# A graph network on one core: the order of the first loads, row statistics by fifths, and where edge unpacking is done

## The chip, the cores and the metric

One core of a Trainium2 chip. The metric is the device time of one execution in microseconds (us), the median of several runs.

## The reference

Two layers over a graph of 6250 nodes with 128 features and 206250 edges sorted by `dst`:

```python
def reference(x, src, dst, edge_type, W0, b0, W_msg, b_msg, emb, W_ih, W_hh, b_ih, b_hh):
    h = relu(layernorm(x))
    norm = clip(degree(src), 1) ** -0.5
    x = x + relu(segment_sum((h * norm)[src], dst)) @ W0.T + b0
    h = relu(layernorm(x))
    messages = segment_sum(h[src] @ W_msg.T + b_msg + emb[edge_type], dst)
    return x + gru_cell(messages, h, W_ih, W_hh, b_ih, b_hh)
```

## The kernel before

The nodes are split into 25 chunks of 250 (125 windows of two nodes). VectorE first finds where each window's edges begin: it counts the `dst` heads, a first gather brings candidates, and a second one brings the edges, which it unpacks into keys. TensorE turns the keys and ScalarE copies them out (`mch`, `mch_s`). For each chunk VectorE then makes one-hots in five batches of 25 windows, with three slots for them; TensorE multiplies them into adjacency counts, and ScalarE evacuates these in 16 units of 8 windows. From chunk 1 on, TensorE also multiplies the counts of the chunk before by the node table of layer 0. That table needs mean and variance of every row of x, which ScalarE takes as 50 sums and 50 squares between its evacuations of chunk 0. VectorE unpacks edges for three chunks at a time, one step behind each batch of every third chunk. Layer 1 reloads the adjacency and runs the gates.

Of the kernel before, what the change touches and what calls it, by code (L numbers as in the profile page):

```python
# [13 lines left out]
BLOCKS = N // LO  # L14
# [15 lines left out]
BATCH = 25  # L30
# [20 lines left out]
PARTS = [(0, 13), (13, 26), (26, 38), (38, BLOCKS)]  # L51
TBATCH = 10
ON_ACT = 2
JUNK = 6

SEMAPHORES = """
heads_in weights_in emb_rows_in dst_in x_in0 x_in1 x_in2 x_in3 x_in4 ends_set ends_in
# [61 lines left out]
def gnn(nc, x, edges, dst, dst_heads, w0t, b0, wmt, bm, emb, wiht, whht, bih, bhh, out):  # L119
# [3 lines left out]
    def sem(name):  # L123
        return sems[name]

    def sb(name, shape, dt):
        return ctx.enter_context(nc.sbuf_tensor(name, shape, dt))
# [4 lines left out]
    with ctx:  # L132
# [84 lines left out]
        h1s = sb("h1s", [128, CB, D], F32)  # L217
        aggr = sb("aggr", [128, CH], F32)
        hst = sb("hst", [128, CH], F32)
        junk = sb("junk", [128, JUNK, D], F16)  # L220

# [122 lines left out]
        def load_x(eng, k):  # L346
            for rows in (slice(0, 112), slice(112, LO)):
                eng.dma_start(x_sb[rows, k * XB:(k + 1) * XB, :], x_v[rows, k * XB:(k + 1) * XB, :])\
                   .then_inc(sem(f"x_in{k}"), 16)

        def sync_prepare(sp):
            sp.dma_start(heads_i[:, :], dst_heads).then_inc(sem("heads_in"), 16)
            for to, a in ((wm_sb[:, :], wmt), (bm_sb[:, :], bm.partition_broadcast(128)), (embs[:, :], emb),
                          (b0_sb[:, :], b0.partition_broadcast(128)), (bg_i[:, :], bih), (bg_h[:, :], bhh)):
                sp.dma_start(to, a).then_inc(sem("weights_in"), 16)
            sp.dma_start(emb_sb.rearrange("p t f -> p (t f)"), emb.rearrange("t f -> (t f)").partition_broadcast(128))\
              .then_inc(sem("emb_rows_in"), 16)
            sp.wait_ge(sem("cand_in0"), 16)
            load_x(sp, 1)
            sp.wait_ge(sem("ends_set"), 1)  # L360
            sp.wait_ge(sem("run_i"), 1)
            sp.dma_start(run0[0:LO - 1, CHUNKS:CHUNKS + 1], run0[1:LO, 0:1], allow_slow_non_contiguous=True)\
              .then_inc(sem("ends_in"), 16)
            sp.wait_ge(sem("runs_in0"), 16)
            for k in range(2, XP):
                load_x(sp, k)
            for to, a in ((w0_sb, w0t), (wih_sb, wiht), (whh_sb, whht)):
                sp.dma_start(to[:, :], a).then_inc(sem("later_in"), 16)
            sp.wait_ge(sem("scaled"), 1)
            for k in range(TA):  # L370
                sp.dma_start(tabv[1][LO + k:LO + k + 1, 0:TB, :, :], embh[TB * k:TB * (k + 1), :, :])\
                  .then_inc(sem("emb_in"), 16)
# [194 lines left out]
        def unpack(v, ch, g, n):  # L567
            for _ in unpack_steps(v, ch, g, n):
                pass
# [156 lines left out]

        def vector_build(v, ch):
            for c in range(CHUNKS):
                steps = iter(())
                if c % AHEAD == 1 and c + 2 < CHUNKS:  # L730
                    steps = unpack_steps(v, ch, c + 2, min(AHEAD, CHUNKS - c - 2))
                for b in range(BATCHES):
                    onehots(v, ch, c, b)
                    if c != 1:
                        next(steps, None)
                    if c == 0:
                        if b == 1:
                            search_runs(v, ch, 2)
                        if b == 2:
                            unpack(v, ch, 1, 2)  # L740
                        if b == 3:
                            search_runs(v, ch, 3)
                        if b == 4:
                            for m in range(4):
                                search_odd(v, ch, m)
                            search_runs(v, ch, 4)
                    if c == 1:
                        if b == 0:
                            search_odd(v, ch, 4)
                            search_runs(v, ch, 5)  # L750
                            search_odd(v, ch, 5)
                            scale_rows(v, ch)
                            rows_vector(v, ch, 2)
                        if b >= 1:
                            split_rows(v, ch, b - 1)
                        if b == 3:
                            rows_vector(v, ch, 3)
                    if c >= 2 and b == 2:
                        post0_x_vector(v, ch, c - 2)
                    if c >= 2 and b == 4:  # L760
                        post0_norm_vector(v, ch, c - 2)
                if c == 1:
                    rows_vector(v, ch, 4)
                    split_rows(v, ch, 4)
                    ch.wait()
                for _ in steps:
                    pass
            post0_x_vector(v, ch, CHUNKS - 2)
            post0_norm_vector(v, ch, CHUNKS - 2)

# [98 lines left out]
        def turn_scalar(act, g):  # L869
            for _ in turn_scalar_steps(act, g):  # L870
                pass
# [18 lines left out]

        def square(act, b):
            positive(act, sem("var0"), b - JUNK + 1)
            act.activation(junk[P, b % JUNK, :], x_sb[P, b, :], ACT.Square, bias=nmean[P, b:b + 1],  # L893
                           accum_out=xvar[P, b:b + 1]).then_inc(sem("var0"), 1)

        def scaled_row(act, b):
# [53 lines left out]
        def row_sums(act, k):  # L950
            act.wait_ge(sem(f"x_in{k}"), 32)
            for b in range(k * XB, (k + 1) * XB):
                positive(act, sem("sums0"), b - JUNK + 1)
                act.activation(junk[P, b % JUNK, :], x_sb[P, b, :], ACT.Copy, accum_out=xsum[P, b:b + 1])\
                   .then_inc(sem("sums0"), 1)

        def scalar_main(act):
            load_x(act, 0)
            row_sums(act, 0)
            act.wait_ge(sem("sq_sum"), 1)  # L960
            act.activation(gsc[:, :], psB, ACT.Sqrt).then_inc(sem("wm_norm"), 1)
            turn_scalar(act, 0)
            row_sums(act, 1)
            for c in range(CHUNKS):
                if c == 1:
                    act.wait_ge(sem("a_square"), 1)
                    act.activation(a0[P, :], a0[P, :], ACT.Sqrt).then_inc(sem("a_root"), 1)
                    act.wait_ge(sem("scale0"), 1)
                    for b in range(ON_ACT * TBATCH):
                        scaled_row(act, b)  # L970
                if c >= 2:
                    post0_aggr_scalar(act, c - 2)
                steps = turn_scalar_steps(act, c + 1) if c + 1 < CHUNKS else iter(())
                for u in range(UNITS):
                    evacuate(act, c, u)
                    if c == 0 and u == 13:
                        for _ in steps:
                            pass
                    if c and 2 <= u <= 6:
                        next(steps, None)  # L980
                    if c == 0:
                        if 1 <= u <= 3:
                            row_sums(act, u + 1)
                        if u == 4:
                            act.wait_ge(sem("sums0"), BLOCKS)
                            act.activation(nmean[P, :], xsum[P, :], ACT.Copy, scale=-1.0 / D).then_inc(sem("mean0"), 1)
                            act.wait_ge(sem("mean0"), 1)
                        if u >= 5:
                            for b in range(5 * (u - 5), min(5 * (u - 4), BLOCKS)):
                                square(act, b)  # L990
                    if c >= 2:
                        if u == 0 and c >= 3:
                            post0_low_scalar(act, c - 3)
                        if u == 5:
                            post0_std_scalar(act, c - 2)
                        if u == 8:
                            post0_h1_waits(act, c - 2)
                            post0_h1_half(act, c - 2, 0)
                        if u == 9:
                            post0_h1_half(act, c - 2, 1)  # L1000
                        if u == 11:
                            post0_hst_scalar(act, c - 2)
                        if u == 13:
                            post0_high_scalar(act, c - 2)
            post0_low_scalar(act, CHUNKS - 3)
            post0_scalar(act, CHUNKS - 2)
# [107 lines left out]
        def tensor_build(pe):  # L1114
            for c in range(CHUNKS):
                sent = 0
                for w in range(CHWIN):
                    build_window(pe, c, w)
                    if c == 0 and w == 4 * BATCH - 1:
                        turn_tensor(pe, 1)  # L1120
                    if c and w == UNIT and c + 1 < CHUNKS:
                        turn_tensor(pe, c + 1)
# [450 lines left out]
```

## Time and profile before

| | |
|---|---|
| time, median of 3 runs | 997.35 us (994.53 to 997.53) |
| profiled execution | 993.72 us, span 991.9 us |
| TensorE matmul busy | 852.4 us, 86% |
| VectorE busy | 808.3 us, 81% |
| ScalarE busy | 515.5 us, 52% |
| GpSimd busy | 74.4 us, 8% |

Busy time is summed over the whole span. The build of the 25 chunks takes about the first 620 us of it, layer 1 the rest. Between 200 and 300 us VectorE is busy for 96.8 us and TensorE for 93.1. Two activations that follow each other overlap by about a tenth of a microsecond, so durations of single instructions don't add up; the chain of waits gives them without the overlap.

### The profile page before, as it was taken

Reading aid. Unit: us, or ns where it says so; the run is one execution under the profiler, and the core shown is the slowest. Engines: PE = TensorE matmul, PEld = TensorE weight load, DVE = VectorE, ACT = ScalarE, POOL = GpSimd, SP = SyncE. Lnnn points to the kernel's source line nnn. Section 1 sums busy time; section 2 is a strip of 40 time slices with the busy share of each in tenths; the row PEclk is TensorE's granted clock in tenths of the full one; section 3 lists DMA queues with packets and bytes.
Section 4 is the critical chain, followed back from the end, with each engine's and each line's share of the span. In section 5 each row is a group of like instructions: output and inputs, shape, how many; then the busy total and the mean of one; then the engine's idle time right before and its main releaser. Section 6 shows DMA issues by size and latency. Waiting matters only on the chain.

```text
span 991.9 us, 21125 instructions
## 1 busy us (share of the span) xinstructions
PE 852.4 (86%) x8908; PEld 758.8 (77%) x8908; DVE 808.3 (81%) x1177; ACT 515.5 (52%) x1051; POOL 74.4 (8%) x71
## 2 busy tenths in 40 slices
PE   1333599898998998989989999989999999999993
PEld 1222488787887887878878888969888889888882
DVE  5959999999999999999999995267766667766666
ACT  2896278687886886868868887211111111111110
POOL 5860100100101001000000000000000000000000
PEclk9999889999999999999999999999999999999997
DMA  4623315443434544333534330266667776666740
GB/s 108 143 68 130 132 50 221 159 159 136 159 141 159 227 174 159 137 137 147 212 134 187 140 141 7 60 237 242 245 245 266 280 269 245 241 246 260 280 162 12
DMA packets 38739, 169.99 MB, mean 171 GB/s; under 512 B 8156, under 2 KB 21667, under 8 KB 35696
## 3 DMA queue, kind: packets, MB, share of 16 engines
q1 hardware_dynamic: 32486, 161.48, 43.2%
q0 software_dynamic: 6000, 6.48, 2.8%
q8 instruction: 71, 1.16, 0.5%
q10 hardware_dynamic: 154, 0.64, 0.2%
q14 instruction: 28, 0.23, 0.1%
HBM read 88.52 MB, written 80.00 MB: 170 GB/s over the span
## 4 chain that ended last, share of the span: by engine, by line
PE 55%; DVE 29%; ACT 11%; issue 3%; DMA 2%; SPq 0%; DVEq 0%
PE ps L1196 25%; PE ps L1074 13%; DVE work L691 9%; DVE work L698 7%; PE ps L1063 7%; ACT ring L881 5%; DVE work L704 2%; PE ps L1162 2%; PE ps L1163 2%; ACT junk L893 2%; DMA tab<-dst 1%; PE ps L1086 1%; PE ps L1167 1%; PE ps L1166 1%; PE ps L1100 1%
## 5 line engine op out<-in xcount | busy, mean ns | idle before, releaser
L1063 PE MATMUL ps<-work 128*128 128x106 f16 x3125 | 437.2, 217 | 86.4 <-ACT ring L881 66.9
L1074 PE MATMUL ps<-ring,tab 125*128 125x250 f16 x2500 | 422.1, 275 | 1.9 <-DVE tab L676 1.2
L881 ACT ACTIVATE ring<-ps 128x848 f16<-128x848 f32 x375 | 330.0, 882 | 98.1 <-PE ps L1063 92.2
L1063 PEld LDWEIGHTS ps<-work 128*128 128x128 f16 x3125 | 291.4, 102 | 108.0 <-ACT ring L881 67.2
L1196 PE MATMUL ps<-ring,tab 125*128 125x250 f16 (+1 forms) x2500 | 277.0, 269 | 0.0
L1074 PEld LDWEIGHTS ps<-ring,tab 125*128 125x128 f16 x2500 | 246.9, 99 | 28.5 <-DVE tab L676 1.5
L1196 PEld LDWEIGHTS ps<-ring,tab 125*128 125x128 f16 (+1 forms) x2500 | 242.6, 97 | 28.8 <-issue 0.3
L691 DVE TENSOR_TENSOR work<-iota_lo,mch 128x3150 f16<-128x3150 f16 x125 | 224.4, 1795 | 26.0 <-PE ps L1063 13.6
L698 DVE TENSOR_TENSOR work<-iota_w,mch 128x1250 f16<-128x1250 f16 x250 | 193.9, 817 | 0.0
L778 DVE TENSOR_TENSOR work<-work,ring 125x3250 f16<-125x3250 f16 (+1 forms) x92 | 161.8, 1779 | 0.0
L1018 ACT ACTIVATE raw<-ps,bg 128x250 f32<-128x250 f32 x50 | 20.7, 466 | 174.9 <-PE ps L1163 174.9
L789 DVE SCALAR_TENSOR_TENSOR raw<-ps,bg_h,raw 128x250 f32<-128x250 f32 x25 | 11.9, 477 | 96.0 <-PE ps L1167 96.0
L704 DVE TENSOR_TENSOR work<-iota_t,mch_s 128x225 f16<-128x225 f16 x125 | 65.9, 527 | 0.0
L463 POOL DMA_INDIRECT raw<-edges,run_i x25 | 37.6, 1502 | 353.5 <-DVE fields L564 287.5
L1011 ACT ACTIVATE raw<-ps,ginv 128x250 f32<-128x250 f32 x25 | 11.8, 470 | 86.8 <-PE ps L1196 86.8
L921 ACT ACTIVATE h1s<-x_sb,pnm,prs 125x128 f32<-125x128 f32 x50 | 23.9, 482 | 24.1 <-DVE pnm L725 24.1
L456 POOL DMA_INDIRECT ring<-dst,row_i x25 | 33.5, 1342 | 16.0 <-DVE row_i L508 8.7
L1162 PE MATMUL ps<-raw,wih_sb 128*128 128x250 f32 x100 | 29.9, 380 | 3.6 <-DMA raw<-h_turned 3.2
L1021 ACT ACTIVATE raw<-raw,bg_i 128x250 f32<-128x250 f32 x25 | 12.6, 504 | 35.5 <-DVE raw L791 35.5
L1163 PE MATMUL ps<-raw,whh_sb 128*128 128x250 f32 x100 | 29.7, 378 | 0.0
L712 DVE TENSOR_TENSOR x_sb<-ps,x_sb 125x256 f32<-125x256 f32 x25 | 12.2, 490 | 20.2 <-PE ps L1088 20.2
L1086 PE MATMUL ps<-w_sb,aggr 128*125 128x128 f32 x100 | 17.1, 294 | 9.3 <-ACT tab L940 9.3
(156 smaller groups left out, 608.9 us busy)
## 6 DMA issues: line engine op xcount, KB each, us to landing
adjacency<-ring SPq DMA_DIRECT2D x23, 2937.5 KB
ring<-adjacency SPq DMA_DIRECT2D x46, 812.5 KB, 6.3
ring<-adjacency SPq DMA_DIRECT2D x46, 750.0 KB, 8.8
adjacency<-ring SPq DMA_DIRECT2D x23, 183.1 KB
h_turned<-hst SPq DMA_DIRECT2D x25, 125.0 KB, 2.0
raw<-h_turned SPq DMA_DIRECT2D x25, 125.0 KB, 2.0
out<-x_sb SPq DMA_DIRECT2D x25, 125.0 KB
x_sb<-x SPq DMA_DIRECT2D x4, 560.0 KB
```

The lines of the kernel that those rows point to most:

```text
L456: gp.indirect_dma_start(cand[P, g, :], None, dst.rearrange("(a n) -> a n", a=1), bass.IndirectOffsetOnAxis(row_i[P, g:g + 1], 1))\
L463: gp.indirect_dma_start(raw[P, g % RAW, :], None, edges.rearrange("(a n) k -> a (n k)", a=1), bass.IndirectOffsetOnAxis(run_i[P, g:g + 1], ...
L691: ch.did(v.tensor_tensor(lohot[:, s, :, 0:even].rearrange("p k (n t) -> p k n t", t=2), iota_lo[:, 0:even].rearrange("p (n t) -> p n t", t ...
L698: ch.did(v.tensor_tensor(combo[:, s, :, cols].rearrange("p k (n t) -> p k n t", t=2), iota_w[:, cols].rearrange("p (n t) -> p n t", t=2).u ...
L704: v.tensor_tensor(typehot[:, s, :, :, :], iota_t[:, :, :].unsqueeze(1).broadcast_to([128, BATCH, 1 + WIN, TB]), mch_s[:, par, :, at, :].re ...
L778: v.tensor_tensor(into, into, part, ALU.add).then_inc(sem("added"), 1)
L881: act.activation(to(x * 2 * u, 2, x), ps[:, s:s + 2, 0:x * SLOTS].rearrange("p b (x h) -> p h b x", h=SLOTS), ACT.Copy).then_inc(sem("evac ...
L1063: last = pe.matmul(ps[:, 2 * (u % 2) + i // BANKW, o:o + WCOLS], lohot[:, s, k, :], combo[:, s, k, :], start=True, stop=True)
L1074: mm = pe.matmul(psD[c % 2], tabv[0][P, h, s, :], adj[c % 2][P, h, :], start=i == 0, stop=i == 2 * BLOCKS - 1)
L1162: pe.matmul(psRZ[:, a, :], wih_sb[:, w], msgs, start=True, stop=False)
L1163: last = pe.matmul(psRZ[:, a, :], whh_sb[:, w], h, start=False, stop=True)
L1196: last = pe.matmul(psD[bank], tabv[1][0:K, h, s, :], adj[slot(m)][0:K, h, :], start=h == 0 and s == 0, stop=h == BLOCKS - 1 and s == 1)
```

## The change

The loads of x wait for the heads, and x's second fifth is loaded with the first by ScalarE's queue; the embedding rows are loaded after the first candidates. ScalarE takes the squares of a fifth of x after that fifth's sums, in buffers of their own. Chunk 1's keys are turned after window 75 of chunk 0 (it was 99) and copied after evacuation unit 10 (it was 13). Unpacking for chunks 3 to 5 is still at the end of chunk 1; from chunk 2 on a step of it follows every third batch, where five consecutive batches of one chunk had one each.

```diff
-JUNK = 6
+JUNK = 3
...
-        junk = sb("junk", [128, JUNK, D], F16)
+        junks = sb("junk", [128, 2 * JUNK, D], F16)
+        junk, junk_sq = junks[:, 0:JUNK, :], junks[:, JUNK:2 * JUNK, :]
...
+            sp.wait_ge(sem("cand_in0"), 16)
             sp.dma_start(emb_sb.rearrange("p t f -> p (t f)"), emb.rearrange("t f -> (t f)").partition_broadcast(128))\
               .then_inc(sem("emb_rows_in"), 16)
-            sp.wait_ge(sem("cand_in0"), 16)
-            load_x(sp, 1)
+            load_x(sp, 2)
...
-            for k in range(2, XP):
+            for k in range(3, XP):
                 load_x(sp, k)
...
-                steps = iter(())
-                if c % AHEAD == 1 and c + 2 < CHUNKS:
-                    steps = unpack_steps(v, ch, c + 2, min(AHEAD, CHUNKS - c - 2))
+                if c >= 2 and c % AHEAD == 2:
+                    g = c + AHEAD + 1
+                    steps = unpack_steps(v, ch, g, min(AHEAD, CHUNKS - g)) if g < CHUNKS else iter(())
                 for b in range(BATCHES):
                     onehots(v, ch, c, b)
-                    if c != 1:
+                    if c >= 2 and (BATCHES * (c - 2) + b) % AHEAD == 0:
                         next(steps, None)
...
                     split_rows(v, ch, 4)
-                    ch.wait()
-                for _ in steps:
-                    pass
+                    unpack(v, ch, AHEAD, AHEAD)
...
-            act.activation(junk[P, b % JUNK, :], x_sb[P, b, :], ACT.Square, bias=nmean[P, b:b + 1],
+            act.activation(junk_sq[P, b % JUNK, :], x_sb[P, b, :], ACT.Square, bias=nmean[P, b:b + 1],
...
+            act.wait_ge(sem("sums0"), XB * (k + 1))
+            at = slice(k * XB, (k + 1) * XB)
+            act.activation(nmean[P, at], xsum[P, at], ACT.Copy, scale=-1.0 / D).then_inc(sem("mean0"), 1)
+
+        def row_squares(act, k, a, b):
+            act.wait_ge(sem("mean0"), k + 1)
+            for n in range(k * XB + a, k * XB + b):
+                square(act, n)
 
         def scalar_main(act):
+            act.wait_ge(sem("heads_in"), 16)
             load_x(act, 0)
+            load_x(act, 1)
             row_sums(act, 0)
             act.wait_ge(sem("sq_sum"), 1)
             act.activation(gsc[:, :], psB, ACT.Sqrt).then_inc(sem("wm_norm"), 1)
+            row_squares(act, 0, 0, XB)
+            row_sums(act, 1)
             turn_scalar(act, 0)
-            row_sums(act, 1)
+            row_squares(act, 1, 0, XB)
+            row_sums(act, 2)
...
-                    if c == 0 and u == 13:
+                    if c == 0 and u == 10:
                         for _ in steps:
                             pass
...
-                        if 1 <= u <= 3:
-                            row_sums(act, u + 1)
-                        if u == 4:
-                            act.wait_ge(sem("sums0"), BLOCKS)
-                            act.activation(nmean[P, :], xsum[P, :], ACT.Copy, scale=-1.0 / D).then_inc(sem("mean0"), 1)
-                            act.wait_ge(sem("mean0"), 1)
-                        if u >= 5:
-                            for b in range(5 * (u - 5), min(5 * (u - 4), BLOCKS)):
-                                square(act, b)
+                        if u == 1:
+                            row_squares(act, 2, 0, XB // 2)
+                        if u == 2:
+                            row_squares(act, 2, XB // 2, XB)
+                        if u in (3, 6):
+                            row_sums(act, u // 3 + 2)
+                        if u in (4, 7):
+                            row_squares(act, u // 3 + 2, 0, XB // 2)
+                        if u in (5, 8):
+                            row_squares(act, u // 3 + 2, XB // 2, XB)
...
-                    if c == 0 and w == 4 * BATCH - 1:
+                    if c == 0 and w == 3 * BATCH:
                         turn_tensor(pe, 1)
```

## Rows read from the trace of the kernel before

**Rows 1.** Timeline of VectorE, 0 to 160: start, duration, operation, [idle before <- releaser].

```profile
5.88 0.18 DVE L482 TENSOR_SCALAR head_q<-heads_i 125x25 f32<-125x25 int32 x1 [4.95 <-DMA heads_i<-dst_heads]
...
17.21 2.08 DVE L603 TENSOR_REDUCE tab<-tab 128x128 f32<-128x1152 f32 x1
...
59.80 0.22 DVE L521 TENSOR_SCALAR run_i<-run 125x6 int32<-125x6 f32 x1
69.94 1.80 DVE L691 TENSOR_TENSOR work<-iota_lo,mch 128x3150 f16<-128x3150 f16 x1 [9.93 <-ACT mch_s L865]
```

**Rows 2.** Chain of waits, 0 to 190: start, duration, what.

```profile
42.12 2.91 ACT junk L954 x20
...
46.84 1.91 ACT junk L893 x10
48.76 0.76 ACT ring L881
```

**Rows 3.** Waits of VectorE, 0 to 640: total us, times, longest.

```profile
DVE work L691 <- PE ps L1063: 13.6, 30, 1.2
```

## The prediction

> Where the change acts first, ScalarE sets the pace. VectorE has its own work of chunk 0 done at 60.0 us and then stands 9.93 us until ScalarE has copied chunk 1's keys at 69.94 [rows 1]. ScalarE comes late because all sums precede all squares and both lie between evacuations: ten sums cost 2.9 us, five squares 1.91, an evacuation 0.76 [rows 2].
>
> The change puts squares of the first fifth and sums of the second into ScalarE's idle time before chunk 0's keys. That work is neither lost nor made cheaper, but it leaves the path. Squares of the second fifth and sums of the third (6.8 us) then follow the keys of chunk 0, so I put the first evacuation at 35 us. From there eleven evacuations (8.4), twenty sums (5.8) and thirty squares (11.5) reach 60.7; 1.6 us of copying gives keys at about 62.3, which is 7.6 us earlier. VectorE's busy stretch behind it moves up by that.
>
> At the start, the heads end a wait of 4.95 us [rows 1]; without x beside them I guess 2 to 3 us less. But the embedding rows now load only after the first candidates, and their reduction, which started at 17.21 [rows 1], will wait about as long. I count zero, within 2 us either way.
>
> In the steady chunks VectorE waits 13.6 us in all for TensorE to free a one-hot slot [rows 3], in chunks with no unpacking; chunks with it make TensorE wait. One step every third batch evens this out. TensorE is nearly as busy, so I count 5 of the 13.6. Layer 1 is untouched.
>
> Sum: 7.6 + 5 = about 13 us, so 984 us, with a range of 975 to 993. The strongest way to the other side: the embedding rows and the early x loads delay the first keys by 5 us, the 6.8 us in front of the first evacuation starve TensorE by more than I count, and smoothing gives nothing, for about 1001 us. Chances: faster 0.86, same 0.08, slower 0.06.

## The result, and the profile after

The changed kernel took 978.03 us (977.03 to 979.45), the kernel before 997.11 us: a ratio of 0.982, 95% interval 0.9808 to 0.9832, so 19 us faster. The profiled span fell from 991.9 to 975.2 us. The prediction was 984 us, 13 faster, with a range of 975 to 993: the time lies in it. The sizes of its terms came out otherwise.

The timeline of VectorE after the change answers to [rows 1] (start, duration, operation, what ended the idle time before):

```profile
2.59 0.26 DVE L483 TENSOR_SCALAR head_q<-heads_i 125x25 f32<-125x25 int32 x1 [1.66 <-DMA heads_i<-dst_heads]
...
19.71 2.10 DVE L604 TENSOR_REDUCE tab<-tab 128x128 f32<-128x1152 f32 x1 [5.58 <-DMA tab<-emb]
...
31.01 1.80 DVE L692 TENSOR_TENSOR work<-iota_lo,mch 128x3150 f16<-128x3150 f16 x1 [1.57 <-ACT mch_s L864]
...
62.30 0.22 DVE L522 TENSOR_SCALAR run_i<-run 125x6 int32<-125x6 f32 x1
65.85 1.86 DVE L692 TENSOR_TENSOR work<-iota_lo,mch 128x3150 f16<-128x3150 f16 x1 [3.33 <-ACT mch_s L864]
```

In the kernel before, the first one-hot of chunk 0 is this line:

```profile
28.40 1.80 DVE L691 TENSOR_TENSOR work<-iota_lo,mch 128x3150 f16<-128x3150 f16 x1 [1.57 <-ACT mch_s L865]
```

The heads came 3.3 us earlier (2.59 against 5.88). The embedding rows then held VectorE for 5.58 us, so the first one-hot of chunk 0 began at 31.01, where it had begun at 28.40. Chunk 1 began at 65.85, 4.1 us earlier than the 69.94 of before. VectorE's wait for its keys fell from 9.93 to 3.33.

The start has given 4 us; the rest came in the steady chunks. From chunk 2 on, VectorE adds layer 0's result to x after batch 2 of each chunk, for the nodes of two chunks back; the last two additions follow the last batch of chunk 24. The first addition (in chunk 2) and the first one behind chunk 24, in the kernel before and then in the changed one:

```profile
130.07 0.53 DVE L712 TENSOR_TENSOR x_sb<-ps,x_sb 125x256 f32<-125x256 f32 x1
...
619.63 0.42 DVE L712 TENSOR_TENSOR x_sb<-ps,x_sb 125x256 f32<-125x256 f32 x1 [10.79 <-PE ps L1088]
```

```profile
127.28 0.53 DVE L713 TENSOR_TENSOR x_sb<-ps,x_sb 125x256 f32<-125x256 f32 x1
...
602.46 0.42 DVE L713 TENSOR_TENSOR x_sb<-ps,x_sb 125x256 f32<-125x256 f32 x1 [10.79 <-PE ps L1101]
```

This stretch, from chunk 2 to the end of the build, took 489.6 us before and 475.2 after: 14.4 us less. As one window each (window, length, busy time and instructions of TensorE, weight load, VectorE, ScalarE and GpSimd, then granted clock, DMA share, GB/s):

```profile
130.07:619.63 489.56, 450.91 (x5509) 404.24 (x5507) 461.58 (x695) 386.38 (x660) 20.37 (x13) 0.98 0.39 150
```

```profile
127.28:602.46 475.18, 444.95 (x5492) 397.74 (x5490) 456.65 (x691) 385.65 (x658) 16.93 (x13) 1.00 0.40 155
```

TensorE stood for 38.7 us of it before and 30.2 after, 8.4 less, and was busy for 6.0 us less with nearly the same matmuls (5509 and 5492 in the traces), at a mean granted clock of 0.98 and 1.00. The two make up the 14.4. What ScalarE waited for shows where they come from. First the waits of ScalarE of the kernel before, 130 to 590 (total, times, longest):

```profile
ACT ring L881 <- PE ps L1063: 67.7, 113, 1.5
ACT h1s L921 <- DVE pnm L725: 23.3, 8, 3.6
```

And of the changed kernel, 127 to 574:

```profile
ACT ring L880 <- PE ps L1076: 61.0, 107, 1.5
ACT h1s L920 <- DVE pnm L726: 15.2, 13, 3.6
```

In each chunk from 2 on, the first of two `h1s` activations waits for VectorE's small norm result `pnm`. Before, six of these holds lasted 3.5 us, in chunks with unpacking. After, one such hold is left, 3.61 us in chunk 2, where the first spread step now lies; the other twelve last 1.2 us at most. One hold in the timeline of ScalarE of the kernel before, in chunk 10, which has unpacking:

```profile
307.79 0.88 ACT L881 ACTIVATE ring<-ps 128x848 f16<-128x848 f32 x1 [0.17 <-PE ps L1063]
312.22 0.49 ACT L921 ACTIVATE h1s<-x_sb,pnm,prs 125x128 f32<-125x128 f32 x1 [3.55 <-DVE pnm L725]
312.62 0.86 ACT L881 ACTIVATE ring<-ps 128x848 f16<-128x848 f32 x1
```

TensorE at the same time, from its timeline:

```profile
309.79 0.27 PE L1074 MATMUL ps<-ring,tab 125*128 125x250 f16 x1
313.54 0.27 PE L1063 MATMUL ps<-work 128*128 128x106 f16 x1 [3.48 <-ACT ring L881]
```

And its clock, by windows of 2 us (columns as above; a clock between the two levels is the mean of its window):

```profile
308.00:310.00 2.00, 2.00 (x28) 1.71 (x25) 2.00 (x2) 0.67 (x1) 0.00 (x0) 1.00 0.02 4
310.00:312.00 2.00, 0.06 (x1) 0.00 (x0) 1.99 (x5) 0.00 (x0) 0.00 (x0) 1.00 0.00 0
312.00:314.00 2.00, 0.46 (x4) 0.41 (x5) 1.97 (x3) 1.78 (x4) 1.17 (x1) 0.83 0.00 0
314.00:316.00 2.00, 2.00 (x17) 1.71 (x15) 1.85 (x3) 0.63 (x1) 1.70 (x2) 0.50 0.14 20
316.00:318.00 2.00, 2.00 (x23) 1.80 (x21) 0.99 (x1) 1.62 (x3) 1.70 (x2) 0.82 0.43 99
318.00:320.00 2.00, 2.00 (x29) 1.86 (x29) 2.00 (x3) 1.40 (x3) 0.01 (x1) 1.00 0.55 149
```

While ScalarE stands, nothing is evacuated, and TensorE stands for 3.48 us. Its granted clock then falls from full speed (2.4 GHz) to 0.50 of it (1.2 GHz): 17 matmuls in 314 to 316, where 308 to 310 had 28. The section "Part 1: The HAM clock gate" of the Trainium skill's page "TensorE: Matmul & The Clock Gate" knows just these two levels and says that an idle engine drops to the lower; the rows agree. What TensorE waited for in the kernel before, 130 to 590, has no line for one-hots; its long waits are these, for evacuations:

```profile
PE ps L1063 <- ACT ring L881: 28.4, 29, 3.5
```

VectorE's waits for a slot, over 0 to 640 of the changed kernel, answer to [rows 3]:

```profile
DVE work L692 <- PE ps L1076: 4.7, 12, 1.3
```

### The profile page after: what moved, and what is told of

It is laid out like the page before. It is cut to its first block, busy times and chain, and to the rows that moved or that the text cites. A ratio compares the mean times of both kernels' runs of the same rounds, so it can differ in the third digit from the quotient of the medians.

```text
span 975.2 us, 21134 instructions
## 1 busy us (share of the span) xinstructions
PE 848.3 (87%) x8908; PEld 754.0 (77%) x8908; DVE 805.4 (83%) x1177; ACT 516.9 (53%) x1055; POOL 70.5 (7%) x71
## 3 DMA queue, kind: packets, MB, share of 16 engines
q8 instruction: 71, 1.16, 0.5%
## 4 chain that ended last, share of the span: by engine, by line
PE 46%; DVE 41%; ACT 7%; DMA 3%; issue 2%; SPq 0%; DVEq 0%
PE ps L1209 25%; DVE work L692 14%; DVE work L699 11%; PE ps L1087 8%; PE ps L1076 4%; DVE work L705 4%; ACT ring L880 3%; PE ps L1175 2%; PE ps L1176 2%; ACT junk L892 1%; DMA tab<-dst 1%; PE ps L1180 1%; PE ps L1179 1%; ACT junk L953 1%; DVE pst L716 1%
## 5 line engine op out<-in xcount | busy, mean ns | idle before, releaser
L1076 PE MATMUL ps<-work 128*128 128x106 f16 x3125 | 430.6, 216 | 69.4 <-ACT ring L880 57.9
L1076 PEld LDWEIGHTS ps<-work 128*128 128x128 f16 x3125 | 288.1, 101 | 91.4 <-ACT ring L880 59.2
L464 POOL DMA_INDIRECT raw<-edges,run_i x25 | 33.8, 1351 | 338.4 <-DVE fields L565 268.5
```

Of the source, the lines that this page charges most:

```text
L464: gp.indirect_dma_start(raw[P, g % RAW, :], None, edges.rearrange("(a n) k -> a (n k)", a=1), bass.IndirectOffsetOnAxis(run_i[P, g:g + 1], ...
L1076: last = pe.matmul(ps[:, 2 * (u % 2) + i // BANKW, o:o + WCOLS], lohot[:, s, k, :], combo[:, s, k, :], start=True, stop=True)
```

## The experiments

All four are compared with the kernel before as measured beside them: 995.63 us (993.53 to 998.62).

**The spread of the unpacking alone**, in the kernel before:

```diff
-                if c % AHEAD == 1 and c + 2 < CHUNKS:
-                    steps = unpack_steps(v, ch, c + 2, min(AHEAD, CHUNKS - c - 2))
+                if c >= 2 and c % AHEAD == 2:
+                    g = c + AHEAD + 1
+                    steps = unpack_steps(v, ch, g, min(AHEAD, CHUNKS - g)) if g < CHUNKS else iter(())
...
-                    if c != 1:
+                    if c >= 2 and (BATCHES * (c - 2) + b) % AHEAD == 0:
                         next(steps, None)
...
-                    ch.wait()
-                for _ in steps:
-                    pass
+                    unpack(v, ch, AHEAD, AHEAD)
```

> The kernel before with only the unpacking spread, one step every third batch. Theory S (the spread is most of the gain): the steady chunks lose their 3.5 us holds of ScalarE and TensorE, a period of three chunks falls from 64.5 to 62.0 us, chunk 1 still begins at 69.9 us, so about 997 - 13 = 984 us. Rival P (the reordered start of the kernel is most of it, and the steady chunks run better because of it): at most 5 us faster, 992 to 997 us.

It took 981.69 us, ratio 0.9856 (0.9829 to 0.9884): 13.9 us faster. Chunk 1 began at 70.02, as before; the stretch from chunk 2 to the end of the build took 475.6 us (131.34 to 606.97), as long as in the changed kernel. Rival P falls.

**The unpacking bunched again**, in the changed kernel (the diff above, backwards):

> The changed kernel with the unpacking back in five consecutive batches of every third chunk. Theory S: the 3.55 us holds before the h1 activation return in every third chunk and the granted clock falls behind them; 978 + 14 = about 992 us, that is 4 to 5 us under the kernel before. Rival P: 978 to 983 us.

It took 990.37 us, ratio 0.9949 (0.9935 to 0.9964): 5.3 us faster than before. The holds are back, in the waits of ScalarE from 130 to 575:

```profile
ACT h1s L922 <- DVE pnm L726: 24.3, 8, 3.5
```

The stretch took 490.7 us (123.82 to 614.51):

```profile
123.82:614.51 490.69, 451.02 (x5496) 404.32 (x5493) 461.72 (x694) 385.55 (x658) 20.37 (x13) 0.98 0.39 150
```

So the two parts add up: 13.9 for the spread and 5.3 for the rest make 19.2, and the whole change gave 19.1.

**Bunched, with the norm one batch earlier.** The first experiment shows that the spread pays; it doesn't show why, since both theories want it. This run keeps the bunching and the uneven load of the run before it, and takes away only the late norm, in every chunk from 2 on (against that run; the lines that bunch the unpacking are left out here):

```diff
-                    if c >= 2 and b == 4:
+                    if c >= 2 and b == 3:
                         post0_norm_vector(v, ch, c - 2)
```

> As the run before it (unpacking in five consecutive batches), but VectorE takes the norm of layer 0 (the two small operations that make pnm) after batch 3 of a chunk, where it was after batch 4. VectorE's work, its distribution over the chunks and its slots are the same. Theory H (the loss came from ScalarE, which takes its instructions in order, standing at the h1 activation until pnm is there, with the evacuations and so TensorE behind it): the 3.55 us holds go, TensorE's clock stays at 2.4 GHz, and most of the 14 us come back, 978 to 984 us. Rival I (imbalance: a chunk with unpacking has more work for VectorE than TensorE's lead of three slots can bridge, as the prediction had it): no change against the bunched run, about 992 us.

It took 967.47 us, ratio 0.9721 (0.9694 to 0.9749): 22.9 us less than the run before it, and faster than theory H had put it. The stretch took 467.0 us (125.56 to 592.55):

```profile
125.56:592.55 466.99, 443.11 (x5492) 396.14 (x5490) 454.44 (x694) 385.22 (x658) 42.16 (x13) 1.00 0.41 157
```

It is 23.7 us shorter than in the run before it: TensorE stands 15.8 us less (39.7 to 23.9) and is busy 7.9 us less with nearly the same matmuls. The waits of ScalarE, 130 to 575:

```profile
ACT ring L882 <- PE ps L1078: 62.6, 116, 1.0
ACT h1s L922 <- DVE pnm L726: 8.5, 6, 1.4
```

The windows of this kernel around one chunk with unpacking and the next (columns as above):

```profile
304.00:310.00 6.00, 5.32 (x68) 4.76 (x68) 6.00 (x8) 4.49 (x10) 6.00 (x1) 1.00 0.74 313
310.00:316.00 6.00, 6.00 (x79) 5.49 (x77) 5.87 (x14) 5.69 (x11) 5.39 (x3) 1.00 0.77 260
316.00:322.00 6.00, 6.00 (x77) 5.37 (x75) 6.00 (x7) 4.93 (x8) 0.58 (x1) 1.00 0.28 83
```

No hold is longer than 1.44 us, the clock of these windows stays at full speed, and VectorE is busy for 17.87 of these 18 us. The gain goes beyond theory H because the earlier norm also shortens the holds of other chunks: 8.5 us of them are listed here and 15.2 in the changed kernel, and TensorE's waits for evacuations are 9.1 us here and 20.0 there. Theory I, which wanted no change, falls as the main cause. A small part of it is left, in TensorE's waits, 130 to 575:

```profile
PE ps L1078 <- DVE work L705: 4.4, 9, 0.7
```

In and just behind chunks with unpacking TensorE now does wait for one-hots, 4.4 us in all. Whether the spread would win these back with the earlier norm was not run.

**The embedding rows loaded early**, in the changed kernel:

```diff
-            sp.wait_ge(sem("cand_in0"), 16)
             sp.dma_start(emb_sb.rearrange("p t f -> p (t f)"), emb.rearrange("t f -> (t f)").partition_broadcast(128))\
               .then_inc(sem("emb_rows_in"), 16)
+            sp.wait_ge(sem("cand_in0"), 16)
```

> The changed kernel with the embedding rows loaded ahead of the wait for the first candidates, as in the kernel before. If the wait of 5.58 us for them is what puts chunk 0's first one-hot at 31.0 us (28.4 before): VectorE's reduction starts at about 14.1 us, the first one-hot at about 26, and the kernel takes about 974 us. Rival (the load then delays the heads, the weights or x by as much, the zero that the prediction counted): 977 to 979 us.

It took 974.43 us, ratio 0.9781 (0.9751 to 0.9811). Against the kernel before as measured beside it that is 21.2 us less, where the change gave 19.1. The timeline of VectorE:

```profile
15.09 0.23 DVE L515 TENSOR_TENSOR tab<-ring,thr 125x66 f16<-125x66 int32 x1 [2.07 <-DMA ring<-dst,row_i]
...
15.87 2.10 DVE L604 TENSOR_REDUCE tab<-tab 128x128 f32<-128x1152 f32 x1
...
27.03 1.80 DVE L692 TENSOR_TENSOR work<-iota_lo,mch 128x3150 f16<-128x3150 f16 x1 [1.58 <-ACT mch_s L864]
```

The wait for the embedding rows is gone. The first candidates now come 1.8 us later (15.09 against 13.27), and the first one-hot 4.0 us earlier; the reduction and the one-hot come 1 to 2 us later than expected (15.87 and 27.03), the time is as expected. So the late load did cost, some 2 to 4 us of the time. The wait differs from profile to profile, which blurs the size: with the late load it was 5.58 us in the changed kernel, 3.31 with the unpacking bunched and 4.34 with the norm earlier as well.

## Why the prediction was right in the time and wrong in two sizes

- **The main cause.** The kernel became 19.1 us faster (997.11 to 978.03 us), and 13.9 of it come from spreading the unpacking: that alone, in the kernel before, took 981.69 us where the kernel before took 995.63. With everything changed but the spread, the kernel took 990.37 us, 5.3 less.
- **What the spread cures is a chain over three engines.** In a chunk with all five unpacking steps, VectorE comes late to the norm behind batch 4. ScalarE stood 3.55 us at the activation that needs this norm (`h1s`), with evacuations behind it that were ready. TensorE, with no accumulator free, stood 3.48 us, and its granted clock then fell to 0.50 (1.2 GHz; 17 matmuls in 2 us where it had run 28). VectorE then waited 1.16 us for TensorE. The section "Engine vs sequencer instructions" of the Trainium skill's page "PSUM — Partial Sum Buffer" states that ScalarE's queue is strictly first in, first out; this trace agrees, with evacuations held for 3.55 us by an activation ahead of them.
- **The prediction had named the wrong coupling.** It said that chunks with unpacking make TensorE wait, while the others make VectorE wait for a one-hot slot, and that evening out the work cures both: uneven load on VectorE, coupled through the one-hots. TensorE did wait in those chunks, but for evacuations (28.4 us in 29 waits between 130 and 590), and the trace of the kernel before lists no wait for one-hots. With the unpacking bunched in the changed kernel and only the norm moved from batch 4 to batch 3, the kernel took 967.47 us against 990.37: same work, same bunches, 22.9 us less. So uneven load was not the main loss. What it still costs there shows as 4.4 us in which TensorE waits for one-hots.
- **The term of the steady chunks was sized by the wrong row.** It was taken as 5 us out of VectorE's 13.6 us of waiting for slots. Measured: 14.4 us from chunk 2 to the end of the build (489.6 to 475.2). VectorE's waits for slots fell by 8.9 us only (13.6 to 4.7). They are where the chain ends, not where it begins; TensorE's rows hold the whole gain: it stood 8.4 us less and was busy 6.0 us less at the higher mean clock. It is a net gain: the spread brought a long hold into chunk 2 (3.61 us, where it had been 1.25).
- **The term of ScalarE in chunk 0 was right in itself.** Squares of one fifth beside sums of another were to bring chunk 1's keys 7.6 us nearer. From the first one-hot of chunk 0 to that of chunk 1 it was 41.5 us before (28.40 to 69.94) and 34.8 after (31.01 to 65.85): 6.7 us less. This is read from the two traces; no run has the new order by itself.
- **The start, up to chunk 0's first one-hot, was counted as zero and cost 2.6 us.** The heads came 3.3 us earlier, more than the guess of 2 to 3. But the embedding rows, loaded only after the first candidates, took 6.4 us to land where the prediction had counted about what the heads gain, and VectorE stood 5.58 us for them. With them loaded early again, the first one-hot began at 27.03 where it had begun at 31.01, and the kernel took 974.43 us.
- **That the time fell in the range is in part luck, for errors of opposite sign met:** 7.6 + 0 + 5, about 13 us (984 us, range 975 to 993), was predicted, and 6.7 - 2.6 + 14.4 = 18.5 measured in the profile, of a span that fell by 16.7. The 1.8 between them were lost between the start of chunk 1 and the addition of layer 0's first result to x in chunk 2 (a gain of 4.1 at the one, 2.8 at the other) and behind the build (17.2 ahead at its end, 16.7 at the end of the kernel). The first loss is as long as the first spread step, which now lies in chunk 2 (1.3 us from 119.07 to 120.35).

## What to carry to other kernels

When one engine waits for another in a steady pipeline, follow the chain to the first instruction that waited for something not ready, and look at what stands behind it in that engine's queue: here a tiny norm held ready evacuations. Before work is spread out to even a load, try moving the small result that others wait for ahead of the big work: one batch earlier was worth 22.9 us here with the work left in a bunch, more than the whole spread (13.9). The two together were not run. A load moved to later should be timed by its own landing (6.4 us for 576 KB), not by the gap that it leaves.

## What the runs showed of the hardware

In the kernel before, TensorE's granted clock fell to 1.2 GHz after a standstill of 3.48 us and was back at 2.4 GHz in the window from 318 to 320; in the changed kernel a standstill of 1.07 us (before the matmul at 326.94) left it at 1.00, and the one of 3.53 us that is left there (before the matmul at 138.28) took it to 0.57 in the window from 138 to 140. I had not counted that a hold is paid for twice, once standing and once at the lower clock: when the norm came a batch earlier, TensorE stood 15.8 us less and was busy 7.9 us less with nearly the same matmuls.
